# Negated means and biases of a batch norm moved from VectorE to ScalarE

**Profiler page.** How to read it: one execution, slowest core, us unless ns; L and a number is a source line. 1 busy time by engine, 2 the same in 40 slices (tenths; PEclk the granted TensorE clock), 3 DMA queues, 4 the chain that set the end, 5 groups by cost and what they waited for, 6 DMA issues and landing times.

```text
span 87.8 us, 1374 instructions
## 1 busy us (share of the span) xinstructions
PE 81.7 (93%) x463; PEld 62.7 (71%) x463; DVE 64.7 (74%) x151; ACT 50.5 (58%) x97; POOL 33.9 (39%) x50
## 2 busy tenths in 40 slices
PE   6999999998999999999999999999998999998910
PEld 2334975685677888889899899999856878565700
DVE  5759993987777956996668488866799997687720
ACT  4257260895459499996976869700028554570940
POOL 5601365599307009605696825700050034010400
PEclk9999999999999999999999999999999999999999
DMA  1899100000000000000000000000000000000085
GB/s 37 296 401 378 49 0 0 0 0 0 0 4 7 0 0 0 0 0 0 11 0 0 0 0 0 0 7 0 0 0 0 0 0 0 0 4 0 14 275 189
DMA packets 2278, 3.68 MB, mean 42 GB/s; under 512 B 224, under 2 KB 1632, under 8 KB 2272
## 3 DMA queue, kind: packets, MB, share of 16 engines
q1 hardware_dynamic: 1984, 3.18, 10.2%
q10 hardware_dynamic: 288, 0.42, 1.4%
HBM read 2.55 MB, written 1.05 MB: 41 GB/s over the span
## 4 chain that ended last, share of the span: by engine, by line
PE 67%; DVE 12%; ACT 8%; DMA 5%; issue 3%; DVEq 0%; ACTq 0%
PE ps L1129 13%; PE ps L1210 10%; PE ps L1096 9%; PE ps L1111 8%; PE ps L952 5%; DMA pa<-in_pack_a 5%; PE ps L1088 4%; PE ps L1003 3%; DVE bn_st L808 2%; PE ps L1260 2%; PE ps L1016 2%; ACT z_h L500 2%; DVE z_st L710 1%; ACT z L624 1%; DVE z L891 1%
## 5 line engine op out<-in xcount | busy, mean ns | idle before, releaser
L759 DVE TENSOR_REDUCE nmx<-ps 128x1 f32<-128x1024 f32 x8 | 9.8, 1222 | 5.3 <-PE ps L1096 5.2
L545 ACT CAST et_h<-ps 128x512 fp32r<-128x512 f32 x16 | 8.6, 590 | 3.5 <-PE ps L1111 2.9
L646 DVE TENSOR_TENSOR et_l<-ps,et_h 128x512 fp32r<-128x512 f32 x16 | 10.2, 682 | 0.4 <-ACT et_h L545 0.4
L539 ACT ACTIVATE ex<-ps,nmx 128x1024 f32<-128x1024 f32 x8 | 9.1, 1133 | 0.0
L1111 PE MATMUL ps<-ident,ex 128*128 128x128 f32 x64 | 8.4, 274 | 0.0
L930 PE MATMUL ps<-const-bfloat16-1.0 128*128 128x512 bf16 x21 | 7.5, 510 | 0.8 <-PEq L1319 0.8
L1111 PEld LDWEIGHTS ps<-ident,ex 128*128 128x128 f32 x64 | 7.3, 140 | 1.0 <-issue 0.2
L426 POOL TENSOR_TENSOR v<-x_sb,z 128x512 f32<-128x512 f32 x4 | 5.1, 1286 | 5.1 <-ACT x_sb L551 5.0
L1088 PE MATMUL ps<-p_h,t_h 128*128 128x512 f32 x16 | 6.6, 415 | 0.0
L1096 PE MATMUL ps<-p_h,t_l 128*128 128x512 f32 x16 | 6.4, 399 | 0.0
L1096 PE MATMUL ps<-p_l,t_h 128*128 128x512 f32 x16 | 6.3, 394 | 0.0
(11 more groups left out here) (214 smaller groups left out, 205.0 us busy)
## 6 DMA issues: line engine op xcount, KB each, us to landing
x_sb<-in_x SPq DMA_DIRECT2D x2, 512.0 KB, 4.6
out<-z SPq DMA_DIRECT2D x4, 128.0 KB, 2.0
w2t_sb<-in_w2t SPq DMA_DIRECT2D x1, 384.0 KB, 5.7
w3t_sb<-in_w3t SPq DMA_DIRECT2D x1, 384.0 KB, 5.8
wz_in_sb<-in_wz3t SPq DMA_DIRECT2D x1, 256.0 KB, 5.9
out<-z SPq DMA_DIRECT2D x1, 256.0 KB, 2.8
out<-z ACTq DMA_DIRECT2D x1, 256.0 KB, 3.0
pb<-in_pack_b SPq DMA_DIRECT2D x1, 164.0 KB, 5.1
```

The costliest lines, as they stand in the source:

```text
L539: nc.scalar.activation(ex[:, i % 2, :], pair(SCORE[i]), ACT.Exp, bias=nmx[:, i:i + 1], accum_out=rsum[:, i:i + 1]).then_inc(ex_done, 1)
L545: nc.scalar.copy(et_h[:, b * HT:(b + 1) * HT, ms(i)], bank(TRANS + b).rearrange("p (j n) -> p j n", j=HT)).then_inc(eth_ready, 1)
L646: return nc.vector.tensor_tensor(dst, src, as32(high), ALU.subtract)
L759: nc.vector.tensor_reduce(nmx[:, i:i + 1], pair(SCORE[i]), axis=AX.X, op=ALU.max, negate=True).then_inc(mx_done, 1)
```

**Timings so far.**

| what | value |
|---|---|
| time before, median of 3 | 89.57 us |
| profiled execution's own time | 89.91 us |
| its span in the profile | 87.8 us |
| TensorE matmul busy | 81.7 us (93%) |
| VectorE busy | 64.7 us (74%) |
| ScalarE busy | 50.5 us (58%) |
| GpSimd busy | 33.9 us (39%) |
| TensorE's share of the chain that ended last | 67% |
| VectorE's share of that chain | 12% |
| ScalarE's share of that chain | 8% |

**Task.**

```python
# layer 2; x is what layer 1 left
t, p, g = Wt @ x, Wp @ x, Wg @ x
att = softmax(t.T @ p)
y = att @ g
z = Wz @ y                                   # 256 channels
mean, var = z.mean(axis=(0, 2, 3)), z.var(axis=(0, 2, 3))
x3 = (z - mean) * rsqrt(var + 1e-5) * gamma + beta + x
# layer 3
t, p, g = Wt3 @ x3, Wp3 @ x3, Wg3 @ x3
att_k = sum_n(p**k * g); y = sum_k(att_k * t**k)
z = Wz3 @ y
out = (z - z.mean()) * rsqrt(z.var() + 1e-5) * gn_w + gn_b + x3
```

**Patch.** ScalarE makes both negated means and both biases. The negation is a multiplication by -1 and the bias an activation with scale and bias by column, where VectorE had a tensor_scalar and a scalar_tensor_tensor. VectorE waits for its scale and goes on to the first piece of x3. On ScalarE the first bias stands ahead of the copy of the gram matrix, and the second behind the first two pieces of x3_h.

```diff
--- before.py
+++ after.py
@@ -582,10 +582,23 @@
 
             act.wait_ge(gram_done, 1)
             nc.scalar.copy(wz3c[:, :, :], ps[:, GRAM_BANK, 0:C].rearrange("p (k m) -> p k m", k=KT)).then_inc(gram_read, 1)
+
+            def channel_bias(m):
+                act.wait_ge(bns_done, m + 1)
+                act.wait_ge(bnnm_done, m + 1)
+                nc.scalar.activation(bn_b[:, m:m + 1], bn_nm[:, m:m + 1], ACT.Identity, scale=bn_s[:, m:m + 1],
+                                     bias=beta[:, m:m + 1]).then_inc(bnb_done, 1)
+
+            for m in range(KT):
+                act.wait_ge(bnmv_done, m + 1)
+                nc.scalar.mul(bn_nm[:, m:m + 1], bn_mv[:, m, 0:1], -1.0).then_inc(bnnm_done, 1)
+            channel_bias(0)
             act.wait_ge(gram_done, 2)
             nc.scalar.copy(gram[:, :], ps[:, GRAM_BANK, C:C + PR]).then_inc(gram_read, 1)
 
             for n, (m, c) in enumerate(X3H_PIECES):
+                if n == KT:
+                    channel_bias(m)
                 act.wait_ge(bnb_done, m + 1)
                 act.wait_ge(x3_ready, 1 + max(i for i, (km, kc) in enumerate(X3_PIECES) if km == m and kc.stop <= c.stop))
                 nc.scalar.activation(x3_h[:, m, c], x3[:, m, c], ACT.Identity, bias=bn_b[:, m:m + 1]).then_inc(x3h_ready, 1)
@@ -819,15 +832,10 @@
                 nc.vector.bn_aggr(bn_mv[:, m, :], bn_st[:, m, :, :].rearrange("p i s -> p (i s)")).then_inc(bnmv_done, 1)
                 dve.wait_ge(bnmv_done, m + 1)
                 nc.vector.tensor_scalar(bn_ve[:, m:m + 1], bn_mv[:, m, 1:2], BN_EPS, None, ALU.add).then_inc(bnve_done, 1)
-                nc.vector.tensor_scalar(bn_nm[:, m:m + 1], bn_mv[:, m, 0:1], -1.0, None, ALU.mult).then_inc(bnnm_done, 1)
 
             def channel_scale(m):
                 dve.wait_ge(bnrs_done, m + 1)
                 nc.vector.tensor_tensor(bn_s[:, m:m + 1], bn_rs[:, m:m + 1], gamma[:, m:m + 1], ALU.mult).then_inc(bns_done, 1)
-                dve.wait_ge(bns_done, m + 1)
-                dve.wait_ge(bnnm_done, m + 1)
-                nc.vector.scalar_tensor_tensor(out=bn_b[:, m:m + 1], in0=bn_nm[:, m:m + 1], scalar=bn_s[:, m:m + 1],
-                                               in1=beta[:, m:m + 1], op0=ALU.mult, op1=ALU.add).then_inc(bnb_done, 1)
 
             for m in range(KT):
                 channel_var(m)
@@ -850,6 +858,7 @@
             dve.wait_ge(v_ready, 2 * KT)
             for m in range(KT):
                 channel_scale(m)
+                dve.wait_ge(bns_done, m + 1)
                 layer2(2 * m)
                 layer2(2 * m + 1)
             dve.wait_ge(bnb_done, KT)
```

**Effect.** New time over old: 0.9944, so faster.

The kernel takes 89.18 us (median of 22 runs, 89.04 to 90.4) against 89.60 us (median of 22 runs of the kernel before, 89.33 to 90.91). The ratio is 0.9944, 95% interval 0.9922 to 0.9965. On the 89.57 us of before that is 89.07 us, a gain of 0.50 us (0.31 to 0.70) where 0.29 was forecast. The ratio leaves out runs far above the fastest of their kernel; wherever this text gives the time outside the span, all runs are in, since that scatter is what is looked at.

What follows compares the result with a forecast made beforehand. The prediction took VectorE's chain of small operations before layer 3 as the bound: two negated means and one bias, 0.06 + 0.06 + 0.14 = 0.26 us, give 89.57 - 0.26 = 89.31; smaller later waits make it 89.28 us, range 89.1 to 89.5.

Steps and rivals of the forecast that it cites:

- TensorE stands waiting for VectorE's small operations, so a shorter chain moves the end: Before layer 3: TensorE idles 0.40 us until the first rounded piece of x3, so VectorE's saving comes off the end.
- 0.06 us for each negated mean, 0.14 us for the bias: VectorE's chain to the first piece of x3: removing two means and one bias saves 0.26 us.
- The root on GpSimd takes nothing back: First half: GpSimd's root ends at 64.82, just ahead of the scale's new start near 64.91, so no saving is lost.
- An operation on one column costs ScalarE 0.20 us: ScalarE's four new operations, two negated means and two biases, were priced at 0.20 us each, with ScalarE idle around them.
- The second bias costs nothing, VectorE is 0.40 us ahead there: Third piece: ScalarE's second bias delays it by 0.2 us, but VectorE delivers it 0.40 us earlier.
- few hundredths of bonus that were added for later pieces: Later pieces: smaller TensorE waits may give a few hundredths more, taking 89.31 to 89.28 us.
- The prediction's strongest rival: ScalarE starts biases late, delaying first and third pieces; 0.34 us lost against 0.26 gained gives 89.65; no separate chance given.
- The span's saving is the kernel's saving: Whole kernel: the chain's 0.26 us was taken straight off the 89.57 us, giving 89.31.
- 0.26 + 0.03 us: Forecast gain: 0.26 us from VectorE's chain to the first piece, the rest from smaller TensorE waits on later pieces.

**Why the prediction was wrong in size, though right in direction.**

89.28 us was forecast, with 89.1 to 89.5 as the range; the measured ratio gives 89.07 us on the same base, just under it.

**The cause of the measured gain.** It has two parts. In the trace, from the statistics of the batch norm to the last stage of the output, the change saved 0.13 to 0.14 us (20.62 to 20.49 and 20.48 us, two traces of each kernel), because VectorE reaches the first piece of x3 sooner. The larger part lies outside the profiled span: time less span was 2.41 us in the mean over 35 runs of the kernel before (1.80 to 3.31) and 1.76 us over 12 runs of the changed kernel beside them (1.68 to 1.96). 0.11 us of span and 0.65 us outside make up the whole difference of the means there, 90.00 to 89.24 us. With that part goes a 16 KB load of instructions behind the span, which both traces of the kernel before have and both of the changed kernel lack; what ties the time to it, and what doesn't fit, stands at the end of this part.

**TensorE stands waiting for VectorE's small operations, so a shorter chain moves the end: right.** TensorE's first matmul of layer 3 came 0.21 us earlier, and its wait shrank from 0.40 to 0.18 us. With only the negated means moved, 0.08 us less to the first piece became 0.08 us less at the output. So what is saved ahead of the first matmul does reach the end, where nothing else is in the way.

**0.06 us for each negated mean, 0.14 us for the bias: the bias right, the means a little too much.** To VectorE's first piece of x3 it was 2.91 us before, 2.83 with only the negated means moved and 2.69 with the bias moved too. The bias was worth the 0.14 us read from the starts, the two means 0.08 us together and not 0.12.

**The root on GpSimd takes nothing back: wrong by about 0.02 us.** It was to end at 64.82 and the scale to start at 64.91, and that gap of 0.09 us was taken for slack. But the scale started 0.10 us behind the end of the root in the changed kernel (root 64.40 + 0.55 = 64.95, scale 65.05), which is 0.02 us later than foreseen, counted from the first statistics (2.49 for 2.47 us). That this handoff became the bound is the reading that fits; no run moved the root. The other 0.02 us to the first piece were lost between scale and piece, and no run shows why.

**An operation on one column costs ScalarE 0.20 us: wrong for the biases.** The duration came from an operation with no operand of its own for scale or bias. The negated means did take 0.20 us, the biases 0.39 and 0.37. The first hid in the time that ScalarE had, though only just: gram copy and first rounded piece follow it without a gap, and the rounded piece starts 0.58 us behind VectorE's start on it, where it was 0.57 before.

**The second bias costs nothing, VectorE is 0.40 us ahead there: wrong.** VectorE was 0.35 us ahead (3.66 us from the first statistics, 4.01 before), and ScalarE used that up. ScalarE took the bias up at 66.64 and began the third rounded piece only at 67.05, though VectorE had begun that piece at 66.22 and, at 0.48 us for a piece, had it ready at 66.70. TensorE's matmuls of that piece began at 67.61, after a distance of 0.34 us where they otherwise follow each other by 0.24. With the second bias alone put back on VectorE the stretch took 20.42 us, 0.07 less than the 20.49 of the changed kernel. That is the 0.07 us between the 0.21 us at the first matmul and the 0.14 at the output. So the few hundredths of bonus that were added for later pieces came with the wrong sign. The prediction's strongest rival, in which both biases hold up ScalarE's pieces, was right about the second and wrong about the first.

**The span's saving is the kernel's saving: this is the step that failed for the time.** 0.26 + 0.03 us were forecast, the trace has 0.14, and the measured time fell by 0.50 (0.31 to 0.70). All terms of the sum were stretches inside the span. The table of before showed 89.91 us for the profiled run and 87.8 us for its span, and the 2.1 us between were taken for a constant. They aren't: the same kernel has anything from 1.8 to 3.3 us there, and the change took 0.65 us off the mean. That the forecast still missed by only 0.21 us is luck: its sum for the span was twice too large, and the part it left out was larger than that sum.

**What sets the time outside is settled only in part.** The changed kernel has it short, 1.76 and 1.79 us in the mean of two sets of runs, and so have two kernels made from it: with six idle fills more on VectorE (1.90) and with six idle operations more on ScalarE (1.82). Six kernels have it long: the kernel before (2.41), the same with only the negated means moved (2.40), with all moved but the second bias (2.48), with six other instructions moved from VectorE to ScalarE (2.20), with six idle operations more on ScalarE (2.59) and with six idle fills more on VectorE (2.29). Two of these were timed on another chip (1.82 and 2.29), where the kernel before had 2.26 us. So the number of instructions on each engine doesn't decide: of two kernels with as many on VectorE and as many on ScalarE, one had 2.59 us and the other 1.90. What the short ones share is that neither bias is on VectorE any more.

The traces sort the kernels in the same way. In every one of the long kernels a fourth 16 KB load of instructions starts late, in five of them 1.1 to 2.3 us behind the end of the span, in the one with only the negated means moved within it, at 81.1 us; the short kernels make only three, the last of them at 57.9 to 59.3 us. In the six executions with the load behind the span, the measured time follows the end of the load. Load and end are counted from the span's start, so the difference of the last two columns says nothing by its size, only by being nearly the same in each row:

| traced execution | load starts, takes | load ends | measured time | end less time |
|---|---|---|---|---|
| before, six idle operations more on ScalarE | 88.60, 0.91 us | 89.51 | 89.26 us | 0.25 us |
| changed, second bias back on VectorE | 88.56, 1.02 us | 89.58 | 89.38 us | 0.20 us |
| before | 88.84, 1.38 us | 90.22 | 89.91 us | 0.31 us |
| before, second trace | 89.81, 1.09 us | 90.90 | 90.59 us | 0.31 us |
| before, six others moved | 89.68, 1.33 us | 91.01 | 90.70 us | 0.31 us |
| before, six idle fills more on VectorE | 90.81, 0.89 us | 91.70 | 91.39 us | 0.31 us |

These six, two of the kernel before and one of each of four edits, spread over 2.1 us, and the difference stays between 0.20 and 0.31 us. Three of the loads start 2.2 to 2.3 us behind their spans; they take 0.89, 1.09 and 1.33 us, and the time outside is 2.9, 3.0 and 3.3 us in the same order. So the load's own duration shows in the time, which speaks against something else that holds up both. The four traced executions of the changed kernel and of the two made from it, without such a load, had 1.70 to 1.86 us outside. But no run took the load away by itself, and several things stay open. With only the negated means moved the trace has no load behind the span, and yet 2.05 us outside, more than any trace of a short kernel. Why the load starts 1.1 us behind the span in some executions and 2.3 us in others isn't known, nor why this edit removes it. And 13 of the 35 runs of the kernel before have less than 1.95 us outside; none of those was traced.

The Trainium skill ("Runtime: NRT & Kernel Launch", section "Instruction fetch mechanics") says that engines refill their instruction memory in blocks of 16 KiB by a queue of their own, and calls the cost of crossing a block mostly hidden. The traces show such blocks of 16 KB and others of 8 KB on a second queue. By that rule a crossing inside the kernel would cost next to nothing, and one trace bears on it and agrees: with only the negated means moved the fourth 16 KB load ran at 81.1 us, within the stretch, and the whole 0.08 us gained ahead of it reached the output. Behind the span the load wasn't hidden, as the table shows.

**What to carry to other kernels.**

Where an engine waits for a chain of one-column operations, read their worth from the starts and not from the durations, and look whose handoff stands close behind: here a gap of 0.09 us was no slack, for the handoff took 0.10. Price an operation on its new engine from a row with the same operands, and look at each place where it stands ahead of work that somebody waits for. Before a gain of half a per cent is credited to a stretch, compare that stretch between anchors in both traces and set time less span of all runs beside it, and look for code loads behind the span; here the larger part of the gain was there.

**What the runs showed of the hardware that was not expected.**

In six executions with a 16 KB load of instructions behind the last instruction, the measured time, 89.26 to 91.39 us, kept the same distance from the end of that load to within 0.11 us.

The time outside the span isn't a constant of the program's size: 1.68 to 1.96 us in 12 runs of one kernel, 1.82 to 3.40 in 12 runs of another whose stretch in the trace differs from it by only 0.14 us.

Code loads can also fall into the final stores. With six idle one-column fills added to VectorE of the kernel before, ScalarE's last stage still came after 20.62 us, yet the span grew by 0.9 us, to a mean of 88.49. The queues of that kernel and of its unedited copy over the span:

```profile
span 87.6 us, 1372 instructions
...
q14 instruction: 3, 0.02, 0.1%
```

```profile
span 88.5 us, 1380 instructions
...
q14 instruction: 4, 0.03, 0.2%
```

The edited kernel has one 8 KB load more within its span. It begins at 85.4 us, while the stores run, and takes 0.89 us, where the ones before it took 0.4 to 0.5. The last data packet ends 1.0 us later than in the copy (87.7 against 86.7 us) though the last stores were issued only 0.2 us later (84.52 against 84.32). The same six fills in the changed kernel cost the span nothing that shows (87.54 us in the mean against 87.48). That the load holds up the stores was not tested by itself.
